# One shared-FFN group moved from the expert loop to the tail

## What was changed

The number of groups in the loop goes from 4 to 3. The 24 pieces that are left are put at every second of the 48 experts, where 32 pieces were put at two of every three. The first tail group is now group 5, so the tail has three groups (5, 6, 7) and not two (6, 7).

```diff
-LOOPED = 4
+LOOPED = 3
...
-PER_LB = 4
+PER_LB = 3
...
         def piece(j):
 
-            return j - j // 3 if j % 3 != 2 else None
+            return j // 2 if j % 2 == 0 else None
```

## What the kernel has to compute

```python
y = einsum('bct,bcd->bdt', x, weights[subjects]) + bias[subjects]   # one 32x32 matrix per sequence
xf = y.reshape(4096, 256)
scores = softmax(xf @ gate_w.T)                 # 64 experts
gate_vals, idx = top_k(scores, 6)
# each expert takes at most 128 of its tokens (the first ones)
h = silu(xe @ w1.T) * (xe @ w3.T)               # 176 wide, per expert
ye = h @ w2.T
routed = sum over a token's kept experts of gate_val * ye
z = (silu(xf @ sw1.T) * (xf @ sw3.T)) @ sw2.T   # shared FFN, 352 wide, all tokens
out = x + routed + z
```

## Where the time went without the edit

| | |
|---|---|
| median of 3 runs | 394.83 us (391.67 to 400.59) |
| profiled execution, its own time | 391.22 us |
| its span | 389.5 us |
| TensorE matmul busy | 321.7 us (83%) |
| VectorE busy | 267.9 us (69%) |
| ScalarE busy | 201.5 us (52%) |
| GpSimd busy | 226.8 us (58%) |
| DMA, mean over the span | 226 GB/s |

### Its profile

The page is one execution under the profiler, slowest core; times in us unless marked ns, Lnnn a source line. Parts: engine busy times, 40 slices in busy tenths (PEclk is TensorE's granted clock), DMA queues, the critical chain, the costliest instruction groups (busy, mean ns, idle before and its releaser), DMA issues. The chain is left out here.

```text
span 389.5 us, 7451 instructions
## 1 busy us (share of the span) xinstructions
PE 321.7 (83%) x2282; PEld 292.8 (75%) x2282; DVE 267.9 (69%) x725; ACT 201.5 (52%) x473; POOL 226.8 (58%) x187
## 2 busy tenths in 40 slices
PE   0685797799377899999999999999999997899630
PEld 0574797678366789999899998999899986689530
DVE  0085797586996568776877767776777686644984
ACT  1366539287464555665566645665566654542300
POOL 5785754202107567888787878878778775660000
PEclk9998879599779999999999999999999999999995
DMA  6399729444946689999999989989999999449997
GB/s 198 115 320 299 213 87 289 145 162 122 359 123 187 152 202 248 254 254 241 218 245 247 250 217 242 251 245 247 220 249 240 249 232 264 79 56 312 361 364 272
DMA packets 63783, 87.92 MB, mean 226 GB/s; under 512 B 9632, under 2 KB 47232, under 8 KB 63744
## 3 DMA queue, kind: packets, MB, share of 16 engines
q1 hardware_dynamic: 50432, 66.45, 53.8%
q0 software_dynamic: 13312, 21.00, 26.9%
HBM read 60.95 MB, written 26.48 MB: 224 GB/s over the span
## 5 line engine op out<-in xcount | busy, mean ns | idle before, releaser
L491 POOL DMA_INDIRECT acc_dram<-front,idx_write x64 | 104.4, 1631 | 37.9 <-issue 18.0
L477 POOL DMA_INDIRECT back<-rows_dram,idx_read x64 | 72.3, 1129 | 29.2 <-issue 16.2
L913 DVE TENSOR_TENSOR ylo<-w,yhi 128x352 fp32r<-128x352 f32 x128 | 66.6, 521 | 5.7 <-issue 2.6
L1238 PE MATMUL bank<-w,front 88*128 88x256 f32 x256 | 66.0, 379 | 2.5 <-ACT front L665 1.9
L1122 PE MATMUL bank<-yhi,sw13hi 128*128 128x256 f32 (+1 forms) x192 | 57.3, 298 | 4.0 <-DVE hf L816 4.0
L1122 PE MATMUL bank<-yhi,sw13lo 128*128 128x256 f32 (+1 forms) x192 | 55.7, 290 | 0.0
L1122 PE MATMUL bank<-ylo,sw13hi 128*128 128x256 f32 (+1 forms) x192 | 55.5, 289 | 0.0
L1220 PE MATMUL bank<-yhi 128*128 128x352 f32 x128 | 49.8, 389 | 5.1 <-DVE ylo L913 5.1
L636 ACT CAST yhi<-w 128x704 fp32r<-128x704 f32 x64 | 50.6, 792 | 0.0
L567 ACT ACTIVATE sg<-bank 128x256 f32<-128x256 f32 (+1 forms) x48 | 18.2, 382 | 62.3 <-PE bank L1122 47.9
L1238 PEld LDWEIGHTS bank<-w,front 88*128 88x128 f32 x256 | 44.9, 189 | 7.0 <-issue 3.4
(11 more groups left out here) (110 smaller groups left out, 709.9 us busy)
## 6 DMA issues: line engine op xcount, KB each, us to landing
w<-w_t SPq DMA_DIRECT2D x64, 352.0 KB
w<-w_t SPq DMA_DIRECT2D x64, 176.0 KB
acc_dram<-zeros SPq DMA_DIRECT2D x15, 512.0 KB
x_all<-x SPq DMA_DIRECT2D x8, 512.0 KB
rows_dram<-front SPq DMA_DIRECT2D x8, 512.0 KB
out<-x_all SPq DMA_DIRECT2D x8, 512.0 KB, 6.7
back<-acc_dram SPq DMA_DIRECT2D x6, 512.0 KB, 6.2
y_all<-acc_dram SPq DMA_DIRECT2D x6, 512.0 KB, 8.8
```

The source lines that it names most:

```text
L477: pool.indirect_dma_start(xe[:, slot, :], None, rows_dram, bass.IndirectOffsetOnAxis(index, 0), bounds_check=N - 1, oob_is_err=False).then ...
L491: pool.indirect_dma_start(acc_dram[a], bass.IndirectOffsetOnAxis(idx_write[:, e:e + 1], 0), ey[:, slot, :], None, bounds_check=N + CAP - 1 ...
L913: nc.vector.tensor_tensor(w13lo[slot % 2][:, k, :], w13[:, slot, k, :], w13hi[slot % 2].bitcast(F32)[:, k, :], ALU.subtract).then_inc(s["w ...
L1238: last = mm(ey_ps, ehT[0:IH, slot % 2, k, :], w2[:, slot, k, :], start=(k == 0), stop=(k == 1))
```

## Expected

The prediction took TensorE and GpSimd to be both full in the expert loop, and VectorE to pace the tail. Loop -3, tail +6 and last store -1 us gave +2 us on a 389.5 us span; it predicted 396 us, range 389 to 402.

## Measured

Run time went up by 1.7%.

| | before | changed |
|---|---|---|
| median of 10 runs | 393.04 us | 401.46 us |
| lowest and highest | 391.50 and 400.59 us | 396.39 and 405.56 us |
| ratio to the kernel before, 95% interval | | 1.0169 [1.0125, 1.0213] |
| span of the profiled execution | 389.5 us | 399.6 us |

The ratio leaves out runs over 1.5% above the fastest of their kernel; without them the changed kernel's median is 399.4 us. Measured again in another set of runs, the changed kernel came to 1.0149 [1.0075, 1.0223]. It is slower by about 1.5 to 1.7%, some 6 to 7 us.

What follows compares the result with a forecast made beforehand.

Steps and rivals of the forecast that it cites:

- GpSimd's cycle holds the loop: Expert loop: GpSimd's scatter, gather and two gaps take 3.25 us per expert, as long as the loop's pace.
- TensorE is full as well: Expert loop before the change: TensorE also full, 2.45 us per expert without a piece, each piece 1.17 us more.
- the loop would give back about 3 us: Expert loop: of 9.4 us of TensorE work taken out, only about 3 us come off over 48 experts.
- GpSimd's floor of 3.16 us: Expert loop: GpSimd's gather and scatter per expert need at best 1.50 + 1.05 + 0.61 us.
- the tail would grow by 6 us: Tail: an added middle group takes 13.2 us and swallows three late sums worth 7.2 us.
- three of the four late sums: End of the tail: VectorE sums of 2.4 us each after the last group's own addition; the added group swallows three.
- the last store would be about 1 us quicker: Kernel end: the last store, 5.4 us after the last sum, about 1 us quicker with fewer stores close before it.
- The rival of a loss over 2%: Loop gives nothing back, third tail group adds nearly its whole 13.2 us: about 404 us; chance 0.13 for slower by over 2%.

## Review

### Why the time went up, and where the prediction held

The main cause of the measured slowdown: the group moved to the tail adds its time there, and the expert loop that it left gives none back, because GpSimd's gather and scatter of each expert set the loop's pace, and not TensorE. Two measurements carry it. With the new loop but only two tail groups, one group's shared FFN left out, the kernel took 392.6 us (0.9971 of before, interval 0.9926 to 1.0015), against 1.0169 with all three: the third group costs about 8 us and the loop gives nothing. And with the row gathers of the changed kernel replaced by plain reads from SyncE, in the same size but of adjacent rows, GpSimd was free of them and the kernel took 390.4 us (0.9914), about 10 us less.

**That GpSimd's cycle holds the loop: right.** The prediction said that a gather and a scatter with their gaps occupy GpSimd for as long as the loop takes for an expert. Scatters started 3.51 us apart before and 3.50 us apart after the change. Loading 22% fewer bytes per expert moved the pace only from 3.50 to 3.41 us, so the DMA traffic isn't the limit. The Trainium skill's page "Perfetto Trace Analysis", section "What "DMA-bound" means", counts an issuing engine that is solid with DMA instructions as a kind of DMA-bound of its own, apart from busy DMA engines; by that rule, the trace agrees, with GpSimd occupied for 3.42 of 3.51 us. The section "DMA Optimizations" of the same page of the Trainium skill says that balancing DMAs over the issuing engines may help in such a case; the trace agrees, with about 10 us for reads issued from SyncE in place of the gathers.

**That TensorE is full as well: wrong.** The prediction began with two engines full at once, and took each piece to cost TensorE 1.17 us of the pace. Taking two thirds of the pieces' matmuls out of the loop of the kernel before left its time at 0.9984 (0.9946 to 1.0021) and its pace at 3.51 us.

**That the loop would give back about 3 us: it gave nothing that can be told from noise.** The 3 us were the small difference of two figures that were both read too low. The pace of 3.23 us per expert came from "13 scatters in 42 us", but the window counts instructions cut by its edges, and the real pace was 3.51 us. GpSimd's floor of 3.16 us came from the same window (19.55 us over 13 scatters make 1.50 us each) and one gather of 1.05 us, where the means in the loop were 1.65 and 1.16 us and the cycle 3.42 us. That so small a gain was forecast is partly luck: both figures were low by about 0.27 us, and their difference stayed small. Measured, the last scatter started 0.5 us earlier (348.40 to 347.90 us), and the kernel with the new loop and a tail of two groups had a span of 389.6 us against 389.5.

**That the tail would grow by 6 us: this is the step that failed.** From the end of the first sum to the end of the last it grew from 25.3 to 36.8 us, by 11.5. Two parts were as forecast: a middle group takes 13.3 us (forecast 13.2), and three of the four late sums are hidden in it (7.0 us, forecast 7.2). What failed is that the last group was taken over unchanged at 15.7 us; it took 20.9. Before, the only down product in the middle of the tail ran while VectorE waited 4.2 us for the first sums from DRAM, and so cost it nothing. The added one has no such wait to hide in: VectorE stood idle for 2.66 us behind it, and for 2.66 to 2.68 us in the four other profiles of this tail. The other 2.7 us are the last product at half clock, 7.3 us and not 4.5. In a second profile of the changed kernel it took 6.1 us and the growth was 10.2 us; with extra matmuls in TensorE's idle stretches it took 4.5 us and the growth was 8.7 us.

The clock's fall came after TensorE had been busy for 1.8 of 5 us, and in the same code its depth differed from one execution to the next, with 7.30 and 6.05 us for the same 36 matmuls. The Trainium skill's page "TensorE: Matmul & The Clock Gate", in "What's actually happening", says of a kernel's start that the number of matmuls at the low clock varies from run to run of one kernel; the traces show such a variation in the tail, by these two durations. A tail of two groups had it as well, with 5.87 us for its last product. Since the kernel with the idle stretches filled wasn't measurably faster (1.0152 against 1.0149), the clock is a part of single profiles here and not a shown part of the median.

**That the last store would be about 1 us quicker, with fewer stores close before it: not shown.** The span ended 3.35 us after the last sum and not 5.36, 2.0 us less. But with the sums as late and as close as before, the kernel with two thirds of the pieces' matmuls left out ended 3.34 us after its last sum, and the one with two tail groups 3.30 us. So the 5.36 us look like a slow end of the one execution that was profiled, and this agreement is luck.

**The sum.** Forecast was -3 + 6 - 1 = +2 us on the span. The two profiles differ by +10.1 us: +0.65 to the end of the first sum, +11.5, and -2.0. By the ratio of the times it is 1.7% or about 6.6 us, as the two profiled executions lie apart from the typical ones: 391.2 us against a median of 393.0 us before, 401.3 us against 399.4 us after. The forecast of a change within 2% came out, but the increase was about three times the 2 us of the sum, and the median of all runs, 401.5 us, lay at the upper end of the range of 389 to 402. The range had to cover a loop term 3 us too hopeful and a tail put at 6 us where the three-group profiles show 8.7 to 11.5. The rival of a loss over 2% had the loop right, which gave nothing back. Its whole third group of 13.2 us wasn't reached, because three sums hidden in the group gave back 7 us, of which the longer last group took 2.4 to 5.2 us.

### What to carry to other kernels

Before moving work off an engine that looks 98% busy, look at the engine that has few, long instructions with only its issue gaps between them; it can set the pace at a busy share of 80%, and then work may leave the full engine without any gain. A stage's pace is read from the starts of one repeated instruction over many rounds, not from a count in a window. Where a stage gets one more round of a pattern, ask for each wait in the old rounds what else was hidden behind it: a copy of the round placed elsewhere doesn't bring that wait along.

### What the runs showed of the hardware that was not expected

- TensorE's busy time says little about its reserve: at 137.75 busy of 140 us the same stretch could do without 226 of its 927 matmuls and did not get shorter, and the busy time then still read 122.16 us.
- 128 rows of 1,280 bytes cost GpSimd 1.13 to 1.16 us in the mean to issue by its indirect DMA, and SyncE could issue plain reads of as many adjacent rows between its weight loads without slowing the loop, at 262 GB/s and a DMA share of 0.99 where 245 GB/s and 0.94 had been.
- In the same three-group tail the last product ran at the full clock (with the gathers replaced by plain reads), or partly or nearly wholly at half clock (two profiles of the changed kernel): 4.54, 6.05 and 7.30 us for 36 matmuls. In a two-group tail it took 4.54 us in the kernel before and 5.87 us in another kernel.
